# Sampling weights computed for one place of a block and shifted by transposes, with clears, norm, blocks and averages reordered

**Profile.** One profiled execution on the slowest core, in us unless ns is written; L12 is line 12 of the kernel. 1 busy time (PEld: TensorE's weight loads), 2 busy tenths in 40 slices (PEclk: granted clock), 3 DMA queues, 4 the chain that ended last, 5 costly groups with the idle time before them and its releaser, 6 DMA issues.

```text
span 64.4 us, 1982 instructions
## 1 busy us (share of the span) xinstructions
PE 52.8 (82%) x829; PEld 38.6 (60%) x829; DVE 39.6 (62%) x113; ACT 32.4 (50%) x73; POOL 10.5 (16%) x27
## 2 busy tenths in 40 slices
PE   4999938792869858999996958799989999769940
PEld 1336827591569656869974725365547979336730
DVE  2804998999999968452131640553996307699870
ACT  2402963799953999960202053342022948359800
POOL 5700999400000320000000000000000000453000
DMA  0989400000000000000000000000000000000002
GB/s 0 253 278 360 189 7 0 0 10 0 0 10 0 0 5 0 0 10 0 0 10 0 0 0 0 0 0 5 10 0 0 0 0 10 0 0 0 0 0 82
DMA packets 1240, 2.00 MB, mean 31 GB/s; under 512 B 144, under 2 KB 720, under 8 KB 1232
## 3 DMA queue, kind: packets, MB, share of 16 engines
q1 hardware_dynamic: 800, 1.35, 6.0%
q10 hardware_dynamic: 432, 0.53, 2.7%
HBM read 1.75 MB, written 0.13 MB: 29 GB/s over the span
## 4 chain that ended last, share of the span: by engine, by line
PE 44%; ACT 19%; DVE 17%; DMA 8%; issue 5%; POOL 2%; SPq 1%; DVEq 0%; ACTq 0%; POOLq 0%
DMA xp<-x_padded 8%; PE psum L508 6%; PE psum L473 5%; PE psum L377 4%; PE psum L596 3%; PE psum L573 3%; PE psum L607 3%; ACT hat_x L729 3%; DVE taps L909 3%; ACT dist_x L726 3%; DVE qk L854 3%; ACT xwt L708 2%; PE psum L631 2%; ACT prblk L743 2%; PE psum L520 2%
## 5 line engine op out<-in xcount | busy, mean ns | idle before, releaser
L377 PE MATMUL psum<-idle_bf 128*128 128x512 bf16 (+1 forms) x33 | 10.7, 431 | 0.9 <-POOL idle_bf L328 0.9
L360 POOL TENSOR_SCALAR xn2t<-t,tmv,trstd 128x64 f32<-128x64 f32 x2 | 1.1, 577 | 32.7 <-ACT trstd L812 32.7
L377 PEld LDWEIGHTS psum<-idle_bf 128*128 128x128 bf16 x33 | 3.2, 111 | 5.2 <-issue 2.8
L426 PE MATMUL psum<-qk,xw 128*64 128x64 f32 (+1 forms) x128 | 4.5, 223 | 1.8 <-ACT qk L704 1.0
L1011 DVE TENSOR_REDUCE spread<-psum 128x2 f32<-128x512 f32 x8 | 4.9, 685 | 1.4 <-PE psum L573 1.4
L408 PE MATMUL psum<-eye,xw 128*120 128x128 f32 x32 | 4.3, 273 | 1.4 <-ACT g L721 1.4
L426 PEld LDWEIGHTS psum<-qk,xw 128*56 128x56 f32 (+1 forms) x128 | 4.0, 134 | 2.3 <-ACT qk L704 1.2
L805 ACT ACTIVATE pe<-psum 128x512 f32<-128x512 f32 x8 | 4.1, 603 | 2.0 <-PE psum L596 2.0
L473 PE MATMUL psum<-prblk,taps_t 128*120 128x128 f32 x32 | 4.2, 279 | 0.9 <-ACT prblk L743 0.6
L473 PEld LDWEIGHTS psum<-prblk,taps_t 128*120 128x120 f32 x32 | 3.7, 183 | 1.5 <-DVE prblk L950 0.9
L408 PEld LDWEIGHTS psum<-eye,xw 128*120 128x120 f32 x32 | 3.6, 137 | 1.6 <-ACT g L721 1.5
(11 more groups left out here) (148 smaller groups left out, 107.7 us busy)
## 6 DMA issues: line engine op xcount, KB each, us to landing
pack_ffn<-pack_ffn_dram SPq DMA_DIRECT2D x1, 481.5 KB, 6.5
pack_l<-pack_l_dram SPq DMA_DIRECT2D x1, 322.0 KB, 5.7
xp<-x_padded SPq DMA_DIRECT2D x1, 288.0 KB, 5.1
pack_l<-pack_l_dram ACTq DMA_DIRECT2D x1, 257.0 KB, 5.4
pack_mid<-pack_mid_dram ACTq DMA_DIRECT2D x1, 135.5 KB, 2.6
x<-x_dram ACTq DMA_DIRECT2D x1, 128.0 KB, 2.5
out_dram<-fin SPq DMA_DIRECT2D x2, 64.0 KB, 1.6
pack_qk<-pack_qk_dram SPq DMA_DIRECT2D x1, 96.0 KB, 2.7
```

The source lines that it names most:

```text
L377: mm(free[:, 0:width], idle_bf[:, :].to_broadcast([128, 128]), idle_bf[:, :].to_broadcast([128, width]), start=True, stop=True)
L426: last = mm(bank[G_BANK[u]][part, PLACES * BH * m:PLACES * BH * (m + 1)], window(n)[:, part], qk[:, PLACES * n:PLACES * n + PLACES, :, :], ...
```

**Old kernel.**

| what | value |
|---|---|
| time, median of 3 runs | 66.01 us (65.71 to 66.42) |
| profiled execution, its time / its span | 66.15 us / 64.4 us |
| busy share of PE, DVE, ACT, POOL | 82%, 62%, 50%, 16% |
| chain that ended last, by engine | PE 44%, ACT 19%, DVE 17%, DMA 8%, issue 5% |
| padded input lands (`xp`) | 6.46 us |
| first patch product (L426) starts | 9.62 us |
| copies of queries (L854), mean of 4 on DVE | 612 ns |
| unit vectors (L883); one axis of offsets (L887) | 280 ns; 460 ns |
| copies of 256 columns: `g` on DVE / ACT, `wf` on DVE / ACT | 418 / 370 ns, 425 / 388 ns |
| eight transposes of windows (L408), in a row | 1.04 us |
| turned taps (L452) | 0.38 us |
| longest idle gap of PE between 5 and 38 us | 1.41 us |
| granted TensorE clock, mean | 1.0 of full speed |

**Task.**

```python
dirs = (avg @ dir_W.T + dir_b).reshape(Bx, HEADS, STRIPS, 2)
dirs = dirs / jnp.maximum(jnp.linalg.norm(dirs, axis=-1, keepdims=True), 1e-06)
off = dirs[:, :, :, None, :] * t[None, None, None, :, None]
g = jnp.clip(base + off, -1.0, 1.0)           # sample points of each pixel
sK, sV = bilinear(K), bilinear(V)             # (B, HEADS, P, 32, HD)
attn = softmax(einsum('bhpd,bhpkd->bhpk', q, sK) * SCALE)
out = einsum('bhpk,bhpkd->bhpd', attn, sV)
# group norm of each head, 1x1 convolution Wo, + bias, + x
```

**Modification.** The weights are computed for place 0 only and turned at once. For the other seven places a transposing product of a shifted slice of `taps_t` gives them; VectorE and ScalarE copy them back. GpSimd clears `prblk` and `wv_heads` before its window copies, of which it now has four. The norm runs without query copies between its steps. `prblk` is laid out with the head ahead of the block. The four groups of averages run in a row, and both outputs follow. Some small work and one load change their engine. A line of "..." marks what is left out.

```diff
@@ layout, banks
-        taps = ...; dist_x, hat_x [128, BJ, BH * KEYS]; away_y, dist_y, nhat_y [128, BI, BH * KEYS]
+        dist_x, dist_y, hat_x, nhat_y [128, BH * KEYS]
-        prblk = sb("prblk", [128, B, PLACES, BLOCKS, HEADS])
+        prblk = sb("prblk", [128, B, PLACES, HEADS, BLOCKS])
-        s_ps, prt_ps, tapst_ps = (bank[1], bank[2]), (bank[1], bank[2]), bank[3]
-        W_BANK = (0, 6, 7, 1, 0, 6, 7, 1)
-        XWT_BANK = (7, 0, 4, 5, 4, 7, 3, 5)
+        s_ps, prt_ps, tapst_ps = (bank[1], bank[2]), (bank[1], bank[2]), bank[0]
+        SHIFTED = (((1,), bank[0][:, 256:512]), ((2, 3), bank[7]), ((4, 5), bank[0]), ((6, 7), bank[7]))
+        W_BANK = (0, 7, 1, 3, 0, 7, 1, 2)
+        XWT_BANK = (7, 4, 5, 6, 3, 4, 5, 6)
-        XW_ON_POOL, XW_ON_ACT, XW_ON_DVE = (5, 6, 7), (1, 3), (0, 2, 4)
+        XW_ON_POOL, XW_ON_ACT, XW_ON_DVE = (1, 5, 6, 7), (3,), (0, 2, 4)
@@ copies
-                    bank[W_BANK[s]][0:WIN, 0:P].rearrange("p (b k h) -> p b k h", b=B, h=HEADS))
+                    bank[W_BANK[s]][0:WIN, 0:P].rearrange("p (b h k) -> p b k h", b=B, h=HEADS))
-            return (prblk[rows, :, places, :, h].rearrange("p b s k -> p b (s k)"),
-                    prt_ps[half][rows, 0:P].rearrange("p (b m) -> p b m", b=B))
+            return (prblk[rows, :, places, h, :],
+                    prt_ps[half][rows, 0:P].rearrange("p (b s k) -> p b s k", b=B, k=BLOCKS))
+
+        def shifted_aps(i):
+            places, ps = SHIFTED[i]
+            return (taps[0:WIN, :, :, :].rearrange("p i j n -> p (i j n)")[:, P * places[0]:P * (places[-1] + 1)],
+                    ps[0:WIN, 0:P * len(places)])
@@ loads: pack_l1 from the queue of SyncE, behind pack_l0, instead of ScalarE's
@@ GpSimd
-            pool.wait_ge(xp_loaded, 16)
-            for bi in XW_ON_POOL:
-                pool.tensor_copy(*xw_copy_aps(bi)).then_inc(xw_pool, 1)
             pool.memset(prblk[:, :, :, :, :], 0.0).then_inc(pr_zeroed, 1)
             pool.memset(wv_heads[:, :, :, :, :], 0.0).then_inc(wv_zeroed, 1)
...
             last.then_inc(wv_ready, 1)
-            (wo_gn[:, 1, :] and xb: now on ScalarE)
+            pool.wait_ge(xp_loaded, 16)
+            for bi in XW_ON_POOL:
+                pool.tensor_copy(*xw_copy_aps(bi)).then_inc(xw_pool, 1)
@@ TensorE
-                if h == 1:
+                if h == 0:
                     (the product of the directions)
             turned_windows(0)
-            turned_windows(1)
+            keep_busy(3, bank[0])
...
+            def turned_taps():
+                pe.wait_ge(tap_ready, 1)
+                for b in range(B):
+                    last = pe.transpose(tapst_ps[:, 128 * b:128 * b + NT], taps[0:NT, 0, 0, 128 * b:128 * b + 128], eye[0:NT, 0:NT])
+                last.then_inc(tapst_done, 1)
+
+            def shifted_taps(i):
+                places, ps = SHIFTED[i]
+                for n, s in enumerate(places):
+                    for b in range(B):
+                        last = pe.transpose(ps[0:WIN, P * n + 128 * b:P * n + 128 * b + 128],
+                                            taps_t[:, b, PAD - SHIFT[s]:PAD - SHIFT[s] + WIN], eye[:, :])
+                last.then_inc(shifted_done, 1)
+
+            pe.wait_ge(qk_act, HEADS)
+            pe.wait_ge(qk_dve, HEADS)
+            pe.wait_ge(dirs_ready, 1)
+            patches(0), patches(1), patches(2), patches(3), turned_taps(), patches(4)
+            pe.wait_ge(tapst_ready, 1);    shifted_taps(0), patches(5)
+            pe.wait_ge(xwt_ready, 1);      shifted_taps(1), patches(6)
+            pe.wait_ge(shifted_dve, 1);    shifted_taps(2), patches(7)
+            pe.wait_ge(shifted_act, 1);    shifted_taps(3)
-            turned_windows(2)
-            keep_busy(2, bank[1])
             def sampled_scores(half):
-                pe.wait_ge(taps_ready, 4 * half + 4)
+                pe.wait_ge(shifted_dve, half + 1)
+                pe.wait_ge(shifted_act, half + 1)
...
+            turned_windows(1)
+            turned_windows(2)
             turned_windows(3)
             turned_windows(4)
             turned_probabilities(0)
...
-            keep_busy(3, bank[0])
+            (the products for cwo_ps, from ahead of the softmax)
             averages(0)
             averages(1)
             averages(2)
+            averages(3)
             outputs(0)
-            keep_busy(1, bank[0])
-            averages(3)
             outputs(1)
             mm(center_ps[:, 0:P], field("l0", "center"), xb[:, :], start=True, stop=False)
-            (t1_ps, two products with xb)
             pe.wait_ge(gsq_ready, 1)
             mm(gmean_ps[:, 0:2], field("l0", "head_mean"), gmv[:, :], start=True, stop=True).then_inc(gmean_done, 1)
-            keep_busy(4, bank[4])
+            (t1_ps, two products with xb)
+            keep_busy(3, bank[4])
@@ ScalarE
-            xw_copy 1; qk_copy 0 to 3; Ln, Exp of the norm; xw_copy 3
-            for dj in range(BJ): Abs to dist_x[dj]; Relu to hat_x[dj]; g_copy(G_ON_ACT[dj])
-            xwt_copy 0, 1, 2
+            qk_copy 0, 1; Ln, Exp of the norm; qk_copy 2, 3
+            Abs to dist_x (first offsets); Abs to dist_y (second); Relu to hat_x; xw_copy 3
+            g_copy(1); xwt_copy(0); taps_t; g_copy(3); g_copy(5); shifted_copy(1); g_copy(7); shifted_copy(3)
-            (softmax:) ex 0, 1; taps_t; wo_gn, wo_bias; blocks 0; xwt_copy 3, 4, 5; w_copy 0; blocks 1; w_copy 2; xwt_copy 6; ...
+            (softmax:) ex 0; xwt_copy 1; ex 1; xwt_copy 2; blocks 0; xwt_copy 3, 4; w_copy 0; blocks 1; w_copy 2; xwt_copy 5, 6; ...
+            (behind w_copy 6:) wo_gn (both), wo_bias, xb
-            act.activation(wo_s[:, 0, :], wo_gn[:, 0, :], ACT.Copy, scale=grstd[:, :]).then_inc(cwo_s_ready, 1)
@@ VectorE
-            xw_copy 0; qk_copy 0, 1; dirs; dirs2; qk_copy 2; norm2; qk_copy 3; clamp of norm2; xw_copy 2; unit; offsets; xw_copy 4; g_copy 0
-            away_y, dist_y, nhat_y (both rows); g_copy 2; tap_weights 0, 1; g_copy 4; tap_weights 2; g_copy 6; tap_weights 3 to 7
+            xw_copy 0; dirs; dirs2; norm2; clamp of norm2; qk_copy 0, 1; unit; offsets(0); qk_copy 2, 3; offsets(1); xw_copy 2
+            nhat_y; taps[:, 0, 0, :]; g_copy 0; xw_copy 4; g_copy 2; shifted_copy(0); g_copy 4; shifted_copy(2); g_copy 6
+            (behind the group mean:) dve.tensor_scalar(wo_s[:, 0, :], wo_gn[:, 0, :], grstd[:, :], None, ALU.mult)
```

More of the change, by code:

```diff
@@ L125, in program @@
         offs = sb("offs", [128, 2, BH * STRIPS, STEPS])
[L126 to L130, removed]
+        dist_x = sb("dist_x", [128, BH * KEYS])
+        dist_y = sb("dist_y", [128, BH * KEYS])
+        hat_x = sb("hat_x", [128, BH * KEYS])
+        nhat_y = sb("nhat_y", [128, BH * KEYS])
         taps = sb("taps", [128, BI, BJ, BH * KEYS])
@@ L197, in program @@
         distx_ready, hatx_ready = sem("distx_ready"), sem("hatx_ready")
-        away_ready, disty_ready, haty_ready, taps_ready = sem("away_ready"), sem("disty_ready"), sem("haty_ready"), sem("taps_ready")
+        disty_ready, haty_ready, tap_ready = sem("disty_ready"), sem("haty_ready"), sem("tap_ready")
+        shifted_done, shifted_act, shifted_dve = sem("shifted_done"), sem("shifted_act"), sem("shifted_dve")
         tapst_done, tapst_ready = sem("tapst_done"), sem("tapst_ready")
@@ L229, in program @@
         G_BANK = (5, 6, 1, 2, 3, 4, 5, 6)
-        s_ps, prt_ps, tapst_ps = (bank[1], bank[2]), (bank[1], bank[2]), bank[3]
-        W_BANK = (0, 6, 7, 1, 0, 6, 7, 1)
-        XWT_BANK = (7, 0, 4, 5, 4, 7, 3, 5)
+        s_ps, prt_ps, tapst_ps = (bank[1], bank[2]), (bank[1], bank[2]), bank[0]
+        SHIFTED = (((1,), bank[0][:, 256:512]), ((2, 3), bank[7]), ((4, 5), bank[0]), ((6, 7), bank[7]))
+        W_BANK = (0, 7, 1, 3, 0, 7, 1, 2)
+        XWT_BANK = (7, 4, 5, 6, 3, 4, 5, 6)
         OX_BANK, o_ps = (1, 2, 4, 3), (bank[5], bank[6])
-        cwo_ps = bank[3]
+        cwo_ps = bank[0]
         gmean_ps, t1_ps = bank[3], (bank[7], bank[2])
@@ L318, in _ @@
             sync.dma_start(packs["l0"][:, :], l0_d).then_inc(l0_loaded, 16)
+            sync.dma_start(packs["l1"][:, :], l1_d).then_inc(l1_loaded, 16)
             sync.dma_start(packs["ffn"][:, :], ffn_d).then_inc(ffn_loaded, 16)
@@ L412, in _, with patches @@
             turned_windows(0)
-            turned_windows(1)
[L416 to L419, removed]
+            keep_busy(3, bank[0])
+            def patches(u):
                 wait_windows(pe, u)
@@ L428, in _ @@
                 last.then_inc(g_done, 1)
-            wait_units(pe, 5, G_ON_ACT, 8, g_act, g_dve)
-            turned_windows(2)
-            keep_busy(2, bank[1])
+            def turned_taps():
[13 more added lines that the diff above has]
+            pe.wait_ge(dirs_ready, 1)
+            patches(0)
+            patches(1)
+            patches(2)
+            patches(3)
+            turned_taps()
+            patches(4)
+            pe.wait_ge(tapst_ready, 1)
+            shifted_taps(0)
+            patches(5)
```

(149 more changed lines are left out.)

**Predicted.** VectorE and ScalarE waits were taken to bound the first stage before, TensorE from the patches after the change. Terms +0.5 - 0.4 - 0.9 - 0.2 = -1.0 us gave 65.0 us, range 64.0 to 66.6.

**Effect.** Change in run time: -3.1%.

The changed kernel takes 64.11 us (median of 4 runs, 63.83 to 65.35) against 66.22 us (median of 4, 65.71 to 66.71): ratio 0.9692, 95% interval 0.9599 to 0.9785. The profiled execution took 65.35 us with a span of 63.6 us; it is one in which TensorE's granted clock fell during the first patches, and the three others, at full clock, had spans of 61.8 to 62.3 us.

What follows compares the result with a forecast made beforehand.

Steps and rivals of the forecast that it cites:

- The clears: First stage, norm: GpSimd clearing before the padded input lands removes the clamp's stall; clamped norm at about 8.6 instead of 10.6 us.
- The query copies behind the norm: VectorE, before the patches: query copies, unit vectors and first offsets take about 3.0 us; patches begin at 11.7 instead of 9.6.
- The shifting: Patches to sampled scores: TensorE bounds, fourteen shifting transposes take 1.8 us; scores end about 20.0 against 19.49 us, +0.5.
- The blocks: Block copies after the scores: head-major blocks write contiguously, so two copies in a row gain 0.4 us.
- The averages: Averages and outputs: averages in a row hide the last copy behind the first outputs and drop one filler, -0.9 us.
- The tail: Group mean and scaling: the earlier group mean and the scaling moved to VectorE give -0.2 us.
- The way to a slower kernel: Before the patches: TensorE idles about 2.5 us; a clock fall there adds 2 us, 67.0 us; slower overall 0.21.

**Why the forecast held, and which of its steps were off.**

The kernel became 2.1 us faster (66.22 to 64.11 us), where 1.0 us had been forecast. The time lies only 0.1 us inside the lower end of the forecast range (64.0 to 66.6 us), mostly because one term of the sum was much too small.

The main cause lies behind the sampled scores: the averages in a row save 0.96 us of their stretch, and the stretch from the scores to the averages is 1.09 us shorter, of which the head-major layout makes 0.84 by the traces. Ahead of that the change nets +0.2 us. There two larger effects nearly cancel, as the runs that undid one part each show: the early clears are worth about 2 us, and the shifting costs 1.9.

- **The clears.** Forecast: with GpSimd's clears ahead of its window copies, the clamped norm is ready at 8.6 us. Measured: 8.32 instead of 10.63. This held. With the clears put back behind the window copies in the changed kernel, the clamp of 32 columns took 2.70 us, the patches began at 12.92 instead of 10.88 us, and the one execution at nearly full clock had a span of 64.3 us instead of 61.8 to 62.3. On the kernel before, the early clears alone gave 0.95 us. They give more beside the norm in a row, because the clamp is then issued at 7.9 instead of 9.4 us and all of that is lost while the clears run. The Trainium skill, page "SBUF — State Buffer", section "Who interferes with whom", states that VectorE's `tensor_scalar` in a two-port mode and GpSimd exclude each other, the later one fully blocked. The trace agrees on the blocking, with 0.18 us for the clamp with GpSimd idle and 2.70 beside the clears, though no run here shows the mode; but the wait went through two clears and not only to the end of the operation in hand, and there the measurement decides. Part of the earlier norm may come from the moved load, which the forecast did not price: in the six profiles with `pack_l1` on SyncE's queue the padded input landed 3.7 to 4.6 us after its issue, in the two with it on ScalarE's 5.1 and 5.6. No run moves that load alone.
- **The query copies behind the norm.** Forecast: 3.0 us from the clamp to the first patch, so a start at 11.7 us. Measured: 2.56 us, 10.88. The term was too large by 0.4; a pair of these copies took 1.06 us, where the mean of 612 ns before makes 1.2.
- **The shifting.** Forecast: from the first patch TensorE is the bound, 8.3 us to the end of the scores, and most of the work saved on seven places comes back. Measured: 8.77 us at full clock, in the run with the outputs put back between the averages; 2.4 of it were turned taps and transposes, which had been put at 2.2. That TensorE is the bound held. With the later start and the longer list the scores end about 0.2 us later than before, where 0.5 was forecast. What the forecast did not see is that the shifting is a loss: with the eight weights computed on VectorE and ScalarE again, and all else as changed, the ratio to the kernel before was 0.9399 against 0.9692, 1.9 us less. In that run the chain left TensorE after the first 64 patch products, went on through VectorE and ScalarE, and reached the end of the scores 8.59 us after the first patch, although the clock fell in it.
- **The blocks.** Forecast: -0.4, for two block copies in a row. Measured: -1.09 for the stretch from scores to averages. This is the step that failed most. With the block-major layout alone put back, the stretch took 9.31 instead of 8.47 us: 0.48 ahead of the first window weights, and the rest behind them, where the products of the second half waited 0.39 us for their block copies. The forecast had left the second half out. By the times the layout is worth 0.4 us, within the noise; the 0.84 is the traces'. The old layout wrote every fourth 4-byte element, and a block copy took 0.63 us on ScalarE against 0.39 with contiguous writes. The Trainium skill, page "SBUF — State Buffer", section "Door 1: The DMA port swizzle", states that accesses which each fall into another 16-byte line pay a penalty; the trace agrees. The other 0.25 us of the stretch were not isolated. The new banks and order of the window copies are the likely place: before, the chain ran through three window copies on ScalarE (1.58 us from 23.14), and in the changed kernel it runs through none.
- **The averages.** Forecast: -0.9, measured -0.96. With the outputs and the filler put back between them the stretch took 6.20 instead of 5.16 us and the whole kernel 1.3 us more by the ratios.
- **The tail.** Forecast: -0.2 for the earlier group mean and the scaling on VectorE, measured -0.14; no run undoes these alone.
- **The way to a slower kernel.** Forecast: TensorE idles 2.5 us and, if the clock falls there, half of its list at half speed adds 2 us. By its own sum half of an 8.3 us list at half speed would add 4 us; 2 us is what 4 us spent at half speed cost. It idled 2.1 us and the clock did fall to 1.2 GHz in the profiled execution; the stretch from patches to scores then took 9.95 instead of 8.77 us, so the price was 1.2. It hit one of four executions, so the median did not pay it. That is in part luck: in three other kernels with the same list ahead of the patches it hit none, two and two of four. With six more fillers in the gap the clock stayed at 1.0 in all six executions, and the time at full clock was the same (ratio 0.9719).

**What to carry to other kernels.**

Undo each part of a bundled change alone: here the headline part cost 1.9 us, and three small ones (clears moved ahead, a layout in which copies write contiguously, products in a row) carried the gain. Work taken off two engines is no gain if it returns as in-order work on a third and makes that list longer than the chain it replaces: here 8.77 us at full clock against 8.59 with a fall of the clock. Before a copy is called hidden, follow its second and later instances too: here the copies of the second half were on the path as well as those of the first.

**What the runs showed of the hardware that was not expected.**

- A clamp of 32 columns on VectorE took 0.18 us with GpSimd idle, 0.49 beside window copies on GpSimd, and 2.70 us when two GpSimd clears (1.81 and 0.53 us) followed window copies without a pause. It came through at 10.59 us, when the second clear was over at 10.56, and not between the two; the records of the clears overlap (8.29 + 1.81 is 10.10, and the second starts at 10.03).
- Copies of 32 partitions x 256 columns from PSUM took 0.63 us each on ScalarE and 0.61 on VectorE when they wrote every fourth element, and 0.39 and 0.43 us (0.78 and 0.86 for two) when they wrote contiguously.
- With 2.1 us without a product ahead of the patches, behind a stretch at full clock, the granted clock of the changed kernel fell to half in the profiled execution and stayed full in the three others. With the clears put back, and 3.9 us without a product in the profiled one, the mean clock was 0.947 to 0.974 in three of four; with six more fillers, and 0.66 us, it was 1.0 in all six.
